# Two attention-and-adjacency layers: Q and K split before the transposed h, and other orders on three queues

## The diff under test

ScalarE: the first tile of h is no longer made here; in each step Q and K of g+2 are split before the transposed h, and z is made behind Q and K instead of before `orest`; `orest` of step 0's heads moves here from VectorE; the last blocks of Wq and Wk change places. VectorE: it makes both first tiles of h; the low part of Wq's block 3 goes ahead of batch 1's statistics; Q and K go before the transposed h. GpSimd: h2's low part goes behind the probabilities; the shift for the first tile goes.

```diff
 # gpsimd
             scales(mv1, mv1_ready, ve1, var1_ready, rs1, rs1_ready, 0, [0])
-            shifts(mv1, rs1, rs1_ready, nm1, nm1_ready, 0, [0])
...
-                if c == 1 and i >= 2:
-                    h2_lo(i - 2)
                 for e in range(2):
                     pool.wait_ge(rtotal_ready, g * 2 + e + 1)
                     pool.tensor_tensor(prob[:, e, :, :], prob[:, e, :, :],
...
+                if c == 1 and i >= 2:
+                    h2_lo(i - 2)
 # scalar
-            act.wait_ge(nm1_ready, 1)
-            act.activation(h[:, 0, :], xr[:, 0, 0, :], ACT.Identity, bias=nm1[:, 0:1], scale=rs1[:, 0:1]).then_inc(h_first_ready, 1)
...
-                if c == 0 and i >= 3:
-                    for t in range(NT):
-                        normalised(i - 2, t)
-                if g >= 2:
+                if g >= 1:
                     orest_of(g - 1)
-                if g == 2 * PAIRS:
-
-                    for t in range(NT):
-                        normalised(0, t)
-                if c == 1 and i + 1 < NB:
-                    hi_of_both("ht", i + 1)
...
                 if g + 2 <= LAST:
                     hi_of_both("qk", g + 2)
+                if c == 1 and i + 1 < NB:
+                    hi_of_both("ht", i + 1)
+                if c == 0 and i >= 2:
+                    for t in range(NT):
+                        normalised(i - 2, t)
                 if g == 0:
+                    weight_hi("wq", 3)
                     weight_hi("wk", 3)
-                    weight_hi("wq", 3)
 # vector
-            dve.wait_ge(rs1_ready, NT)
-            dve.tensor_scalar(h[:, 1, :], xr[:, 0, 1, :], mv1[:, 1, 0:1], rs1[:, 1:2], ALU.subtract, ALU.mult).then_inc(h_ready, NT)
+            for t in range(NT):
+                dve.wait_ge(rs1_ready, t + 1)
+                dve.tensor_scalar(h[:, t, :], xr[:, 0, t, :], mv1[:, t, 0:1], rs1[:, t:t + 1], ALU.subtract, ALU.mult).then_inc(h_ready, 1)
...
                     drain_both("qk", 2)
+                    weight_lo("wq", 3)
                     statistics1(1)
                     mean_variance(st1, stats1, mv1, mv1_ready, 1, range(NT))
-                    weight_lo("wq", 3)
...
-                if g == 1:
-
-                    dve.wait_ge(attn_filled, 2)
-                    for e in range(2):
-                        dve.tensor_copy(orest[half_of(e), :], probT[e][HD:P, 0:N]).then_inc(orest_ready, 1)
                 if g >= 1:
                     omain_of(g - 1)
-                if c == 1 and i + 1 < NB:
-                    drain_both("ht", i + 1)
...
                     drain_both("qk", g + 2)
+                if c == 1 and i + 1 < NB:
+                    drain_both("ht", i + 1)
 # tensor
-            pe.wait_ge(h_first_ready, 1)
             for t in range(NT):
-                if t == 1:
-                    pe.wait_ge(h_ready, NT)
+                pe.wait_ge(h_ready, t + 1)
```

More of the change, by code:

```diff
@@ L197, in adjacency_layers @@
         stats2, mv2_ready, rs2_ready, z_ready, xb_ready = (sem(n) for n in ("stats2", "mv2_ready", "rs2_ready", "z_ready", "xb_ready"))
-        h_first_ready, nm1_ready, nm2_ready = sem("h_first_ready"), sem("nm1_ready"), sem("nm2_ready")
+        nm1_ready, nm2_ready = sem("nm1_ready"), sem("nm2_ready")
         h2_hi_done, h2_ready = sem("h2_hi_done"), sem("h2_ready")
@@ L390, in _ @@
                 if g == 2:
-                    pool.wait_ge(h_first_ready, 1)
                     pool.wait_ge(bo_loaded, 16)
@@ L512, in _ @@
                 if g == 1:
-                    act.wait_ge(nm1_ready, 1 + NT)
+                    act.wait_ge(nm1_ready, NT)
                     for t in range(NT):
```

## What the kernel has to compute

```python
def layer0(x):                       # x: (64, 256, 512), adj: (256, 256), 8 heads of 64
    h = maximum(layernorm(x), 0)
    q, k, v = h @ Wq + bq, h @ Wk + bk, h @ Wv + bv
    scores = q k^T / 8 + (1 - adj) * -1e9          # per head
    return x + softmax(scores) v @ Wo + bo
def layer1(x):
    h = maximum(layernorm(x), 0)
    return x + (adj @ h) @ weight + bias
```

## The kernel as it stood

| | before |
|---|---|
| median of 3 runs | 342.78 us |
| profiled execution, its time | 343.65 us |
| its span on the slowest core | 341.9 us (cores 340.0 to 341.9) |
| TensorE matmul busy | 334.4 us (98%) |
| VectorE busy | 239.9 us (70%) |
| ScalarE busy | 221.9 us (65%) |
| GpSimd busy | 180.8 us (53%) |
| granted TensorE clock | 0.999 to 1.0 on all cores |

### Its profile

The page is one execution under the profiler, slowest core; times in us unless marked ns, Lnnn a source line. Parts: engine busy times, 40 slices in busy tenths (PEclk is TensorE's granted clock), DMA queues, the critical chain, the costliest instruction groups (busy, mean ns, idle before and its releaser), DMA issues.

```text
span 341.9 us, 11027 instructions; the slowest of 8 cores (340.0 to 341.9 us)
## 1 busy us (share of the span) xinstructions
PE 334.4 (98%) x4575; PEld 307.0 (90%) x4575; DVE 239.9 (70%) x693; ACT 221.9 (65%) x582; POOL 180.8 (53%) x214
## 2 busy tenths in 40 slices
PE   8989999999999999999999999999999999999996
PEld 8879999999889889999889989898989998999885
DVE  3777868788679665886469766587567764668663
ACT  3777877777877476674766667575666756775440
POOL 2264756665498426373294732765254642874341
DMA  6946700000001030001200011000100001000103
GB/s 179 240 169 130 274 4 2 2 2 4 2 2 33 2 126 2 2 3 52 75 0 3 4 69 57 2 2 3 64 2 2 2 3 63 3 2 2 61 2 123
DMA packets 10953, 15.12 MB, mean 44 GB/s; under 512 B 652, under 2 KB 5272, under 8 KB 10904
## 3 DMA queue, kind: packets, MB, share of 16 engines
q1 hardware_dynamic: 10744, 13.90, 12.8%
q0 software_dynamic: 160, 0.52, 1.0%
HBM read 10.23 MB, written 4.19 MB: 42 GB/s over the span
## 4 chain that ended last, share of the span: by engine, by line
PE 86%; DVE 3%; DMA 3%; SPq 2%; POOL 2%; ACT 2%; issue 2%; POOLq 0%; DVEq 0%; ACTq 0%
PE dense L875 35%; PE dense L819 24%; PE probT L980 9%; PE score L961 7%; PE probT L943 4%; DMA xr<-L_gnn_Wv 3%; PE dense L1102 2%; PE score L1102 1%; PE dense L890 1%; SPq L252 1%; PE dense L1119 1%; PE score L927 1%; POOL prob L380 1%; DVE pT_lo L569 1%; SPq L262 1%
## 5 line engine op out<-in xcount | busy, mean ns | idle before, releaser
L380 POOL TENSOR_TENSOR prob<-prob,rtotal 128x512 f32<-128x512 f32 x64 | 65.8, 1041 | 68.7 <-DVE rtotal L640 68.7
L523 ACT ACTIVATE prob<-logit,low 128x256 f32<-128x256 f32 x128 | 64.2, 503 | 26.7 <-DVE low L692 24.8
L819 PE MATMUL dense<-hT_hi,wq_hi 64*128 64x256 f32 x208 | 58.1, 279 | 0.3
L819 PE MATMUL dense<-hT_hi,wk_hi 64*128 64x256 f32 x208 | 58.1, 279 | 0.0
L819 PE MATMUL dense<-hT_hi,wq_lo 64*128 64x256 f32 x208 | 57.7, 277 | 0.0
L819 PE MATMUL dense<-hT_hi,wk_lo 64*128 64x256 f32 x208 | 57.7, 277 | 0.0
L819 PE MATMUL dense<-hT_lo,wk_hi 64*128 64x256 f32 x208 | 57.6, 277 | 0.0
L819 PE MATMUL dense<-hT_lo,wq_hi 64*128 64x256 f32 x208 | 57.6, 277 | 0.0
L658 DVE SCALAR_TENSOR_TENSOR omain<-probT,bias_cols,orest 64x256 f32<-64x256 f32 x64 | 30.6, 478 | 35.0 <-ACT orest L466 33.9
L343 POOL TENSOR_TENSOR oT_lo<-omain,oT_hi 128x256 fp32r<-128x256 f32 x32 | 23.6, 739 | 58.5 <-ACT oT_hi L470 58.5
L692 DVE CUSTOM_DVE_ANT_0 logit<-score,mask 128x256 f32<-128x256 f32 x128 | 48.7, 419 | 6.2 <-PE score L961 6.2
(11 more groups left out here) (198 smaller groups left out, 1086.8 us busy)
## 6 DMA issues: line engine op xcount, KB each, us to landing
xr<-x SPq DMA_DIRECT2D x7, 512.0 KB, 3.8
out<-xr SPq DMA_DIRECT2D x7, 512.0 KB, 3.0
stage<-L_gnn_Wq SPq DMA_DIRECT2D x4, 256.0 KB, 6.0
stage<-L_gnn_Wk SPq DMA_DIRECT2D x4, 256.0 KB, 6.3
xr<-L_gnn_Wv SPq DMA_DIRECT2D x2, 512.0 KB, 8.3
stage<-L_gnn_Wo SPq DMA_DIRECT2D x4, 256.0 KB, 6.7
stage<-L_gnn_weight SPq DMA_DIRECT2D x4, 256.0 KB, 8.5
xr<-x SPq DMA_DIRECT2D x2, 256.0 KB, 2.9
```

The source lines that it names most:

```text
L380: pool.tensor_tensor(prob[:, e, :, :], prob[:, e, :, :], rtotal[:, e * NT:(e + 1) * NT].unsqueeze(2).to_broadcast((P, NT, N)), ALU.mult).t ...
L523: act.activation(prob[:, e, t, :], logit[:, e, t, :], ACT.Exp, bias=low[:, k:k + 1], scale=-1.0, accum_out=total[:, k:k + 1]).then_inc(exp ...
L819: mm = pe.matmul(accs[part][:, 0:N], (wq, wk)[part][s][own, k, cols(c)], hT_of(n // PAIRS)[m][own, k, :], start=(phase == 0 and k == 0 and ...
```

## Expected

The prediction took TensorE to bound the kernel, busy 334.4 of 341.9 us. Its terms summed as 342.8 - 0.4 + 0.85, or 343.2 us, range 342.0 to 344.0 us.

## Timing with the edit

The kernel needs nearly the same time, 0.45% more.

The changed kernel takes 344.5 us (344.3 to 344.91, 6 runs); the kernel before, on the same chip, 342.85 us. The medians differ by 1.65 us; the ratio is 1.0045, 95% interval 1.0031 to 1.0059, which makes it slower by 1.5 us.

What follows compares the result with a forecast made beforehand.

Steps and rivals of the forecast that it cites:

- +0.65 us in step 1: Low part of Wq's last block delays batch 1's statistics, shift and normalisation, so step 2's scores wait 0.65 us more.
- +0.2 us in step 5: Transposed h split behind Q and K; VectorE's 0.71 us idle takes most of their work, adding 0.2 us of wait.
- -0.4 us in steps 8 and 9: Expected gain of 0.4 us: 0.2 us wait for the probabilities and about 0.2 us of a 0.35 us gap.
- the few places where TensorE stands: TensorE's steps follow without a break, so the change was claimed to act only through its listed waits, 0.2 to 0.8 us.
- a gain of 0.2 us behind step 8: Before the Q and K products after step 8: ScalarE splits them ahead of the normalisation, winning about 0.2 of 0.35 us.
- The 0.2 us wait for the probabilities: TensorE's wait for the probabilities, claimed won because GpSimd no longer puts y's low part before them: 0.2 us.
- The opening: Kernel start: an earlier first tile of h gives nothing, as the first product waits for the weight's low part.

## Afterwards

### Why the prediction was wrong, and where it was right

**The main cause.** The change put pieces of work later on engines that were not the bottleneck, and TensorE came to wait for them in places where there was no spare time. z on ScalarE and y's low part (h2's) on GpSimd cost 0.77 us in the two steps 29 and 30, to which the prediction gave nothing; step 1 cost 0.48 us, of which the next step returned 0.08. That is 1.17 us of the 1.37 us by which the time from the scores of step 1 to those of step 31 grew (282.39 to 283.76 us in the traces); most of the rest, 0.19 us, is in the steps 11 to 28. The kernel became slower by 1.5 us by the ratio of 1.0045 (medians 342.85 and 344.5 us). With z, y's low part and the low part of Wq's last block put back, and the transposed h split ahead of Q and K again, the kernel took 343.3 us beside 343.29 us for the kernel before; with all of them but the order of h put back it took 343.47 us beside 343.28 us. The prediction's sum was +0.65 us in step 1, +0.2 us in step 5 and -0.4 us in steps 8 and 9; the traces show +0.40 us, nothing (-0.04) and nothing (+0.06) for these, and the 0.77 us that it had no term for.

**The step that failed: only places where TensorE already stood were counted.** The prediction said that the change "acts only through the few places where TensorE stands". A wait can be made as well as lengthened. z, normalised on ScalarE, was counted only as a gain of 0.2 us behind step 8, since Q and K come ahead of it. But z had stood in ScalarE's idle time ahead of `orest` (still 0.67 us idle there after z; 2.08 us without it), and behind Q and K only 0.92 us were idle before the split of v, for 1.52 us of z: the split of v in step 29 began 0.16 us after the scores instead of 0.24 us ahead, and the attention waited. In most such steps nothing comes of it, because TensorE has a dense product of 2.8 us ahead of the attention; in step 29 that product is half as long (1.40 us). From step 29 to step 30 it took 8.41 us instead of 8.03 us, and with z alone put back 8.03 us again.

**The low part behind the probabilities was counted as a gain too.** The 0.2 us wait for the probabilities in step 9 did go. But the low part then ends 2.5 us of GpSimd work later, and in step 30 y's product is the first thing behind the scores: 8.15 us instead of 7.76 us, and 7.76 us again with that one move put back. In other steps a Q and K product of 1.4 us comes ahead of y. The prediction asked what waits for the work that moved up, and not who reads the work that moved down, and where it is read earliest.

**Step 1: the wait was the right one, its size was not, and three other pieces were left out.** The prediction added 0.65 us because the low part of Wq's last block delays the statistics of batch 1, which end with the shift that GpSimd makes for ScalarE's normalisation. The measured interval grew by 0.48 us. It splits at the end of the shift (medians of the cores, us; the third column is the same on all cores of a kernel within 0.02 us):

| kernel | scores of step 1 to the end of the shift | from there to the scores of step 2 | interval |
|---|---|---|---|
| before | 2.46 | 7.13 | 9.60 |
| changed | 2.88 | 7.21 | 10.08 |
| changed, Wq's low part behind the statistics again | 2.81 | 7.21 | 10.02 |
| before, with Q and K split ahead of the transposed h | 2.46 | 7.92 | 10.38 |
| changed, with z, y's low part, Wq's low part and the order of h put back | 2.80 | 6.68 | 9.49 |

The shift came 0.42 us later instead of 0.65 us; this is most of the loss. A later shift moves the scores of step 2 by as much: on one core, where x came late, the shift ended 0.69 us later and the interval was 0.68 us longer (fourth kernel of the table, 11.06 us). Putting the statistics first again gave back only 0.06 us. By the traces, the exchange of Wq's and Wk's last blocks on ScalarE then held the shift up: it made GpSimd's low part of Wk's block 0.52 us later, so that it ran into VectorE's low part of Wq's, behind which the shift ended. No run put that exchange back alone. The prediction had no term for it. Nor had it one for the second part of the interval: Q and K ahead of the h cost 0.79 us there (7.13 to 7.92), since VectorE works in that stretch without a gap, and `orest` on ScalarE, with the order of h left as it was, saved 0.45 us (7.13 to 6.68); both together cost 0.08 us. That they nearly cancel is luck for the predicted 0.65 us.

**Step 5: the term was right and did not last.** The prediction added 0.2 us for the transposed h split last, and the step took 0.23 us more (9.03 for 8.80 us). The next step took 0.27 us less (7.84 for 8.11 us): the low parts of Q and K, 0.8 us, no longer stand on VectorE between the h and the logits, and the attention that had waited for pT's low part started 3.60 us after the scores instead of 3.77 us. Step 10 returns the same 0.27 us to step 9. A wait that one step shows is a loss only if the next step doesn't return it.

**The gains did not come.** The prediction expected 0.2 us from the gap ahead of the Q and K products after step 8 and 0.2 us from the wait for the probabilities. The products in step 9 do start 0.79 us after the scores instead of 1.10 us, but ScalarE then comes to oT's high part later, because of z, and the product of Wo waits 0.26 us for the low part: the attention starts 4.43 us after the scores instead of 4.32 us. With z alone put back these are 1.10 and 4.32 us again, and step 9 takes 9.79 us instead of 9.91 us, so this part of the change was a loss of 0.12 us. The wait for the probabilities went, but the one for the transposed h behind it ended at nearly the same time: the scores of step 10 start about 0.15 us after the h's low part is done both before (9.41 us after the scores of step 9) and after (9.76 us). With h2's low part alone put back the wait for the probabilities returned (0.18 us) and the interval stayed at 9.91 us.

**The opening was right.** The prediction gave it nothing, because the first product waits for the low part of Wq's first block. The scores of step 0 start at 15.13 us after and 15.19 us before (medians of the cores, which spread from 14.4 to 15.8 us).

### What to carry to other kernels

When work on an engine that is not the bottleneck moves to a later place, find its earliest reader over all steps, not in a typical one; here the last steps, where the fillers are shorter or the order differs, had no slack. Before a place in a queue is given to other work, see whether the engine idles there: z and h2's low part had stood in idle time and cost nothing. When one piece is put back and nothing returns, look for the piece that the same wait falls to next before the theory is dropped: in step 1 the statistics were first again on VectorE, and the shift behind them still came late on GpSimd. Measure a change of order by the intervals between a fixed instruction of the steps, on every core, since a list of waits shows neither what a later step returns nor which small waits are new.

### What the hardware showed that was not expected

The same low part of Wq's last block took VectorE 1.13 us on one core of the changed kernel (core 1) and 0.69 us on another. On core 1 GpSimd was still busy with the probabilities when it began, and its own subtraction then took 1.74 instead of 1.28 us. A larger one, Wv's, shows the same. VectorE and GpSimd on the slowest core (core 1) of the changed kernel:

```profile
18.75 2.20 DVE L568 SCALAR_TENSOR_TENSOR wv_lo<-xr,wv_hi 128x1024 fp32r<-128x1024 f32 x1 [0.73 <-ACT wv_hi L425]
...
17.48 2.39 POOL L337 TENSOR_TENSOR wv_lo<-xr,wv_hi 128x1024 fp32r<-128x1024 f32 x1 [1.58 <-ACT wv_hi L425]
...
23.11 1.74 POOL L337 TENSOR_TENSOR wk_lo<-stage,wk_hi 128x512 fp32r<-128x512 f32 x1
```

GpSimd's piece ended at 19.87 (17.48 + 2.39); VectorE's, which took 1.23 us in the kernel before, where GpSimd was idle, began at 18.75 and ended at 20.95, 1.08 us after that. It stood until GpSimd was done. Of the Trainium skill, the page "SBUF — State Buffer", section "SBUF: two separate sides", says that VectorE and GpSimd share a pair of ports, that an operation of VectorE with two inputs in SBUF and one of GpSimd that reads SBUF exclude each other there, and that whichever starts first has them for the whole instruction. The trace agrees, with the 1.08 us after GpSimd's end for a piece that takes 1.23 us alone. On that core the shift of batch 1 ended 3.16 us after the scores of step 1 instead of 2.88 us, and the interval from 1 to 2 was 10.37 us, against 10.08 us on most others. No run took the overlap away by itself. A short instruction can be held up too: the first step of that shift, an addition of 128x2 on GpSimd (`ve`), took 0.48 us in the kernel before, where it ended 0.05 us after VectorE's low part of Wq's last block, and 0.19 us in the changed kernel, where that low part was done before it began. That is how statistics that ended 0.70 us later made the shift only 0.42 us later.
